# DVE's order in three slots of a cross-attention and expert block: statistics and second norm ahead of the mask products

## The chip, the cores and the metric

One core of one Trainium2 chip. The metric is the device time of one execution in microseconds (us), as the median of several runs. Engines are named as the profile names them: PE (TensorE, with PEld for its weight loads), DVE (VectorE), ACT (ScalarE), POOL (GpSimd), SP (SyncE, which only issues transfers here). L898 is line 898 of the kernel.

## What is computed

2048 tokens of width 256 go through one cross-attention against 512 keys and one feed-forward layer with eight experts, of which each token uses one. Cut to what matters:

```python
def layernorm(x): return (x - mean(x)) / sqrt(var(x) + 1e-5)

# attention, 16 heads of 16, 512 keys
q, k = fq_sym(scaled q per token and head), fq_sym(k)      # rounded to 127 levels
attn = fq_unsigned(softmax(q @ k.T))                       # rounded to 255 levels
x = x + (attn @ fq_sym(v)) @ Wp + bp                       # q, k, v from layernorm(x) and the context

# experts
a = layernorm(x)
idx = argmax(a @ router_w.T)
for e in range(8):                                         # weights rounded to -1, 0, 1
    g, u = act_quant(a) @ wg[e].T, act_quant(a) @ wu[e].T
    y = act_quant(square(relu(g)) * u) @ wd[e].T
    out += where(idx == e, y, 0)
x = x + out
```

## The kernel before, in words

The tokens are cut into 16 tiles of 128 (one token per partition). Each tile passes through attention and then through the experts, and the stages of several tiles are interleaved by hand: while the attention of tile t runs, tile t+1 gets its queries, tile t+2 its first norm (`ahead`, `ahead2`), tile t-1 its projection, second norm and routing (`back1`), tile t-2 its gate and up products (`ffn1`), and tiles t-3 and t-4 their down products (`ffn2`, `ffn3`). Tiles 0 to 3 and 12 to 15 are written out, tiles 4 to 11 are a hardware loop over four tiles at a time; every engine has its own `tile_work(t)` with its own order, and the engines meet in semaphores.

The attention of a tile runs in eight slots `u` = 0 to 7, one per pair of heads, and a slot begins on each engine with that engine's part of the attention. Two banks of scores alternate. For a pair: PE multiplies queries and keys into a bank (`score`, L1355), DVE takes the maximum over 512 keys for the two heads (`maxima`, L898), POOL makes the exponential's bias from it in two small products of 128x2 (`bias`, L692 and then L696, into `nb`), ACT takes the two exponentials out of the bank (`exps`, L560), which frees it for the pair two further on. SP transposes the probabilities by a transfer, and PE multiplies them with the values two slots later. In slot u DVE's maximum is that of pair u + 2, so slots 6 and 7 already serve the next tile.

Behind its attention part each engine does a share of the other stages, in a fixed order. What the change and the prediction touch:

- On DVE: `first_stats`, `first_aggregate`, `first_norm` (L852, L857, L863: the first layer norm, 128x256), `second_stats`, `second_aggregate`, `second_norm` (L1086, L1091, L1096: the second one), and `by_expert` (L1153), the mask product. It multiplies a transposed tile with the transposed expert mask to 128 x (8 x 128) bf16, once for each of two chunks, into `am` (for gate and up) or `hm` (for down), so that the matmuls of all experts add up to each token's own. In slots 2 and 3 it makes `am` behind `query_scaled` and `query_rounded` (L882, L889).
- On POOL: in each slot `bias` comes first, then in slot 0 `hidden_rounded` (L668 into `h_m`, 128x256, then L673 into `h_q`), in slot 4 `hidden_scale` (L740, L743 into `h_scale`) and `second_rstd` (L660, then L662 into `rstd`), which waits for the second aggregate, in slot 3 `result` (L758 into `y`).
- On ACT: in slot 1 the copy of the transposed mask (L504 into `maskT`) stands between the exponentials of two pairs.
- On PE: `down` needs the two chunks of `hm`, its first two parts the first chunk and its last two the second; in slot 5 `turn_first_norm` transposes the first norm behind `gate_up` part 2, in slot 6 `turn_second_norm` the second norm.

Each DVE instruction that uses the result of another waits for it by a semaphore. The first norm's `rstd` is made three slots earlier (slot 1, for slot 4), so only the second norm's is close to its use.

Of the kernel before, what the change touches and what calls it, by code (L numbers as in the profile page):

```python
# [19 lines left out]
def cross_attention_moe(nc, x, ctx_t, wq, wkv, wp, biases, router, w_experts, out):  # L20
# [37 lines left out]
    with ctx:  # L58
# [254 lines left out]
        def shift(tile, by):  # L313
            return tile[0], tile[1] + by

        def number(tile):

            return tile[1] if tile[0] is None else None

        def exists(tile):  # L320

            return tile[0] is not None or 0 <= tile[1] < TILES
# [5 lines left out]
        def after(eng, what, tile, nth=None):  # L328


            if not exists(tile):
                return
            eng.wait_ge(what.sem, what.value(tile, what.per_tile if nth is None else nth))
# [5 lines left out]
        def parity(tile):  # L339

            return tile[1] % 2
# [17 lines left out]
        def carry(eng, name):  # L359


            eng.sem_inc(reached[name], 1)
# [14 lines left out]
        def x2_slot(t):  # L377

            return tile_slot(t, 4)

        def arrived(eng, sems, t):

            p = parity(t)
            fixed = 8 * (t[1] - p) + 16
            eng.wait_ge(sems[p], fixed if t[0] is None else t[0] * 8 + fixed)
# [438 lines left out]
        def _(dve):  # L824
# [25 lines left out]
            def first_stats(t):  # L850
                arrived(dve, x_ln_in, t)
                nc.vector.bn_stats(bn1[:, :], x_ln[:, parity(t), :]).then_inc(bn1_done.sem, 1)  # L852
# [6 lines left out]
            def first_norm(t):  # L859

                after(dve, rstd1_done, t)
                after(dve, lnT1_psum, shift(t, -1))
                nc.vector.tensor_scalar(ln1[:, :], x_ln[:, parity(t), :], mv1[:, 0:1], rstd1[:, :],  # L863
                                        ALU.subtract, ALU.mult).then_inc(ln1_done.sem, 1)
# [28 lines left out]
            def maxima(t, pair):  # L893
                t, pair = unit(t, pair)
                if not exists(t):
                    return
                after(dve, scores_done, t, pair + 1)
                nc.vector.tensor_reduce(s_max[:, pair % 2, :], scores[pair % 2][:, :, :], axis=AX.X, op=ALU.max) \  # L898
                    .then_inc(max_done.sem, 1)
# [138 lines left out]
            def weights_abs(n):  # L1038

                m, e = n % 3, n // 3  # L1040
                dve.wait_ge(got_experts[e], 16)
                nc.vector.tensor_reduce(w_abs[:, m, e:e + 1], raw(n), axis=AX.XY, op=ALU.add,
                                        apply_absolute_value=True).then_inc(w_abs_ready_dve, 1)
# [44 lines left out]
            def second_aggregate(t):  # L1088
                after(dve, bn2_done, t)
                carry(dve, "dve")  # L1090
                nc.vector.bn_aggr(mv2[:, :], bn2[:, :]).then_inc(mv2_done.sem, 1)  # L1091

            def second_norm(t):
                after(dve, rstd2_done, t)
                after(dve, lnT2_psum, shift(t, -1))
                nc.vector.tensor_scalar(ln2[:, :], x2[:, x2_slot(t), :], mv2[:, 0:1], rstd2[:, :],  # L1096
                                        ALU.subtract, ALU.mult).then_inc(ln2_done.sem, 1)
# [39 lines left out]
            def expert_steps(t):  # L1137
                after(dve, mask_done, t)
                nc.vector.tensor_tensor(sel_t[:, :, :], mask[:, :].unsqueeze(1).broadcast_to([P, 2, EXPERTS]),
                                        tab[:, :, :], ALU.mult).then_inc(sel_chain.sem, 1)  # L1140

            def expert_select(t):
                after(dve, sel_chain, t)
                nc.vector.tensor_reduce(sel[:, parity(t), :], sel_t[:, :, :], axis=AX.X, op=ALU.add) \
                    .then_inc(sel_done.sem, 1)
# [30 lines left out]
            def hidden_inverse(t):  # L1176
                after(dve, h_chain, t, 2)
                nc.vector.reciprocal(h_inv[:, :], h_abs[:, :]).then_inc(h_chain.sem, 1)
# [6 lines left out]
            def tile_work(t):  # L1185
                ahead, ahead2, ahead3 = shift(t, 1), shift(t, 2), shift(t, 3)
                back1, ffn1, ffn2, ffn3 = shift(t, -1), shift(t, -2), shift(t, -3), shift(t, -4)
                for u in range(PAIRS):
                    maxima(t, u + 2)
                    if number(t) == 0 and u + 1 < len(ABS_COUNTS):  # L1190
                        first = 3 * ABS_SPLIT + sum(ABS_COUNTS[:u + 1])
                        for n in range(first, first + ABS_COUNTS[u + 1]):
                            weights_abs(n)
                    if u == 0:
                        if exists(ffn2):
                            hidden_inverse(ffn2)
                        if exists(ffn1):
                            expert_steps(ffn1)
                        if exists(ffn2):
                            hidden_factor(ffn2)  # L1200
                        if exists(ffn1):
                            expert_select(ffn1)
                        if exists(ffn3):
                            by_expert(ffn3, 1, hm, hT, hT_done, hm_done, y_psum)
                        if exists(ahead2):
                            first_stats(ahead2)
                    if u == 1:
                        if exists(back1):
                            sums_inverse(back1)
                        if exists(ahead2):  # L1210
                            first_aggregate(ahead2)
                        if exists(back1):
                            heads_normalised(back1)
                        if exists(ahead):
                            query_steps(ahead)
                            query_inverse(ahead)
                    if u == 2:
                        if exists(ahead):
                            query_scaled(ahead)
                        if exists(ffn1):  # L1220
                            by_expert(ffn1, 0, am, aT, aT_done, am_done, gu_psum)
                    if u == 3:
                        if exists(ahead):
                            query_rounded(ahead)
                        if exists(ffn1):
                            by_expert(ffn1, 1, am, aT, aT_done, am_done, gu_psum)
                    if u == 4:
                        if exists(ahead2):
                            first_norm(ahead2)
                        if exists(back1):  # L1230
                            second_stats(back1)
                            second_aggregate(back1)
                    if u == 5:
                        if exists(ffn2):
                            by_expert(ffn2, 0, hm, hT, hT_done, hm_done, y_psum)
                        if exists(back1):
                            second_norm(back1)
                    if u == 6:
                        if exists(back1):
                            input_max(back1)  # L1240
                            input_step(back1)
                            input_inverse(back1)
                    if u == 7:
                        if exists(back1):
                            logit_max(back1)
                        if exists(ffn1):
                            hidden(ffn1)
                        if exists(back1):
                            logit_rank(back1)
                        if exists(ffn1):  # L1250
                            hidden_max(ffn1)
                        if exists(back1):
                            logit_top(back1)
                            expert_mask(back1)
                        if exists(ffn1):
                            hidden_abs(ffn1)
                    if number(t) == 0 and u == WP_AT:
                        output_rows()
                    if t[0] is None and 8 * t[1] + u == W_FROM - 1:
                        weight_steps()  # L1260
                    if t[0] is None and 0 <= 8 * t[1] + u - W_FROM - 1 < 3 * EXPERTS // W_EACH:
                        weights_ternary(W_EACH * (8 * t[1] + u - W_FROM - 1))

            run(dve, tile_work)

            hidden_inverse(THIRD_LAST)
# [354 lines left out]
```

## Time and profile before

| | us |
|---|---|
| median of 3 runs | 389.71 (388.77 to 391.49) |
| the profiled execution, whole | 387.19 |
| its span, first to last instruction | 385.4 |
| mean granted TensorE clock in it | 0.853 |

The rows further below come from that one profiled execution, so sums are made against 387.19. In the page's second part each digit is a fortieth of the span. In a timeline a row is: start, duration, engine, line, operation, output from input, and in brackets how long the engine had stood idle before and what released it. In the chain of work that ended last a row is: start, the time that the piece held the chain, what it was.

### The profile page before, as it was taken

What the parts mean: (1) busy time and instruction counts of PE and PEld (TensorE: products, weight loads), DVE (VectorE), ACT (ScalarE), POOL (GpSimd) and SP (SyncE); (2) the same over time, 40 slices, a digit from 0 to 9 for tenths busy, and PEclk for the clock granted to TensorE, in tenths of its full rate; (3) what the DMA queues carried; (4) which work ended last, traced back from release to release, by engine and by line L of the source; (5) the groups of instructions that cost most, each with busy time, mean ns of one, the idle gap of its engine ahead of it and who ended that gap; (6) DMA issues with size and microseconds to landing.
All of it is one profiled execution on the core that took longest, in us unless ns stands there. A gap on an engine that the chain in (4) does not pass through costs nothing.

```text
span 385.4 us, 9043 instructions
## 1 busy us (share of the span) xinstructions
PE 323.4 (84%) x2466; PEld 183.4 (48%) x2482; DVE 326.7 (85%) x720; ACT 294.5 (76%) x710; POOL 184.6 (48%) x537
## 2 busy tenths in 40 slices
PE   1955798879999989999989999899999898985953
PEld 0552244344545555555455555455555454544632
DVE  5797989998978999898987899989999989883641
ACT  1498698979888889888888788988888988883220
POOL 7331458864434545454544454545464635442322
PEclk9975556559588999898998899989899989897998
DMA  8973567546776968667876657675877786863000
GB/s 250 371 293 57 110 125 116 107 96 118 142 113 120 137 131 151 131 121 147 138 137 136 126 111 152 132 153 115 133 147 134 150 132 106 157 131 68 20 22 27
DMA packets 155746, 50.72 MB, mean 132 GB/s; under 512 B 146429, under 2 KB 153085, under 8 KB 155710
## 3 DMA queue, kind: packets, MB, share of 16 engines
q1 hardware_dynamic: 152990, 43.22, 59.4%
q10 hardware_dynamic: 2720, 7.08, 5.0%
q8 instruction: 15, 0.25, 0.3%
q14 instruction: 21, 0.17, 0.2%
HBM read 12.33 MB, written 2.10 MB: 37 GB/s over the span
## 4 chain that ended last, share of the span: by engine, by line
DVE 25%; PE 23%; ACT 20%; issue 19%; POOL 5%; DMA 4%; ACTq 2%; SPq 1%; DVEq 1%; POOLq 1%
ACT probs L560 13%; DVE s_max L898 12%; PE scores L1355 5%; PE front L1329 3%; POOL nb L696 3%; PE ffn L1478 2%; PE back L1445 2%; ACT w_scratch L499 2%; POOL nb L692 2%; DMA probsT<-probs 2%; PE ffn L1433 2%; DMA wkv_sb<-in_wkv 2%; PE heads_out L1373 2%; PE back L1462 2%; ACTq L490 2%
## 5 line engine op out<-in xcount | busy, mean ns | idle before, releaser
L560 ACT ACTIVATE probs<-scores,nb,q_scale 128x512 uint8<-128x512 f32 x256 | 196.9, 779 | 44.6 <-POOL nb L696 44.1
L898 DVE TENSOR_REDUCE s_max<-scores 128x2 f32<-128x1024 f32 x128 | 155.2, 1213 | 21.7 <-PE scores L1355 20.5
L1355 PE MATMUL scores<-kT,qT 48*128 48x512 bf16 x256 | 87.4, 437 | 22.3 <-ACT probs L560 17.9
L692 POOL TENSOR_TENSOR nb<-s_max,q_nscale 128x2 f32<-128x2 f32 x128 | 33.5, 262 | 136.0 <-DVE s_max L898 122.8
L1355 PEld LDWEIGHTS scores<-kT,qT 48*128 48x128 bf16 x256 | 20.2, 94 | 80.9 <-ACT probs L560 57.9
L1433 PE MATMUL ffn<-gu_w,am 128*128 128x512 bf16 x210 | 54.8, 382 | 1.1 <-issue 0.4
L1373 PEld LDWEIGHTS heads_out<-V,probsT 128*128 128x128 f16 x1024 | 37.6, 98 | 33.9 <-issue 25.1
L560 ACT ACTIVATION_READ_ACCUMULATOR probs<-scores,nb,q_scale 128x1 f32 x256 | 51.4, 201 | 0.0
L1373 PE MATMUL heads_out<-V,probsT 128*128 128x16 f16 x1024 | 46.4, 172 | 3.1 <-DMA probsT<-probs 3.1
L696 POOL TENSOR_TENSOR nb<-nb,ln_levels 128x2 f32<-128x2 f32 x128 | 40.6, 317 | 10.0
L1478 PE MATMUL ffn<-dn_w,hm 128*128 128x256 bf16 x256 | 39.9, 309 | 3.0 <-DVE hm L1153 3.0
L1478 PEld LDWEIGHTS ffn<-dn_w,hm 128*128 128x128 bf16 x256 | 27.1, 111 | 12.2 <-issue 5.5
L1433 PEld LDWEIGHTS ffn<-gu_w,am 128*128 128x128 bf16 x224 | 19.6, 99 | 19.7 <-issue 4.9
L1329 PE MATMUL front<-wq_sb,lnT 128*128 128x256 f32 x64 | 26.6, 513 | 0.0
L1153 DVE TENSOR_TENSOR hm<-maskT,hT 128x1024 bf16<-128x1024 bf16 x32 | 21.6, 682 | 5.7 <-issue 3.5
L1153 DVE TENSOR_TENSOR am<-maskT,aT 128x1024 bf16<-128x1024 bf16 x32 | 21.8, 682 | 3.9 <-ACT maskT L504 3.9
L1445 PE MATMUL back<-wp_sb,attnT 128*128 128x256 f32 x64 | 20.8, 458 | 0.0
L662 POOL TENSOR_TENSOR rstd<-var,minus_half 128x1 f32<-128x1 f32 x32 | 17.8, 556 | 2.5
L765 POOL TENSOR_SCALAR w_raw<-w_raw,w_inv 128x512 f32<-128x512 f32 x24 | 17.5, 740 | 0.0
L504 ACT ACTIVATE qT<-front 128x1024 bf16<-128x1024 bf16 x16 | 16.3, 1019 | 0.9 <-PE front L1339 0.9
L504 ACT ACTIVATE lnT<-front 128x256 f32<-128x256 f32 x16 | 6.3, 392 | 11.2 <-issue 11.2
L1316 PE MATMUL back<-rT,lnT 128*128 128x8 f32 x64 | 10.1, 266 | 5.4 <-ACT lnT L504 5.3
(168 smaller groups left out, 518.3 us busy)
## 6 DMA issues: line engine op xcount, KB each, us to landing
w_raw<-in_w_experts ACTq DMA_DIRECT2D x8, 768.0 KB, 10.1
x_ln<-in_x SPq DMA_DIRECT2D x16, 128.0 KB, 2.3
x_res<-in_x SPq DMA_DIRECT2D x16, 128.0 KB, 2.5
probsT<-probs SPq DMA_TRANSPOSE x128, 3.1
out_x<-y SPq DMA_DIRECT2D x16, 128.0 KB, 1.8
ctxT<-in_ctx_t ACTq DMA_DIRECT2D x1, 512.0 KB, 5.1
wkv_sb<-in_wkv SPq DMA_DIRECT2D x1, 512.0 KB, 6.6
bias_row<-in_biases SPq DMA_DIRECT2D x1, 260.0 KB
```

The costliest lines, as they stand in the source:

```text
L504: nc.scalar.activation(to, bank, func).then_inc(done.sem, 1)
L560: nc.scalar.activation(low[:, j, :, 0], scores[i][:, j, :], ACT.Exp, bias=nb[:, i, j:j + 1], scale=q_scale[:, parity(t), hd:hd + 1], accum ...
L692: nc.gpsimd.tensor_tensor(nb0[:, i, :], s_max[:, i, :], q_nscale[:, parity(t), 2 * pair:2 * pair + 2], ALU.mult) \
L696: nc.gpsimd.tensor_tensor(nb[:, i, :], nb0[:, i, :], ln_levels[:, :], ALU.add) \
L898: nc.vector.tensor_reduce(s_max[:, pair % 2, :], scores[pair % 2][:, :, :], axis=AX.X, op=ALU.max) \
L1153: nc.vector.tensor_tensor(to[:, c, :, :], maskT[:, parity(t), :, :], src[:, c, :].unsqueeze(1).broadcast_to([P, EXPERTS, P]), ALU.mult).th ...
L1329: ins = nc.tensor.matmul(front[:, 0:D], lnT1[:, c, :], wq_sb[:, c, :], start=False, stop=(c == DC - 1))
L1355: last = nc.tensor.matmul(scores[pair % 2][:, j, :], qT[r, parity(t), pair, :], kT[r, pair, :], start=True, stop=True)
L1373: last = nc.tensor.matmul(heads_out[:, hd * HD:(hd + 1) * HD], probsT[:, pair % RING, j * KC + k, :], V[:, k, hd * HD:(hd + 1) * HD], star ...
L1433: last = nc.tensor.matmul(gate_bank(t), am[:, c, e, :], gu_w[:, c, e, :, :].rearrange("p a n -> p (a n)"), start=(i == 0), stop=(i == DC * ...
L1445: nc.tensor.matmul(back[:, 0:D], attnT[:, c, :], wp_sb[:, c, :], start=False, stop=False)
L1478: last = nc.tensor.matmul(ffn[:, 0:D], hm[:, c, e, :], dn_w[:, c, e, :], start=(i == 0), stop=(i == DC * EXPERTS - 1))
```

## The change

Three slots of DVE's `tile_work` change their order; no instruction is added, dropped or altered, and the part behind the loop over the tiles, written out by hand, stays as it was. In slot 0 `first_stats` goes ahead of the mask product for down, in slot 4 the second statistics and their aggregate go ahead of the first norm, in slot 5 the second norm goes ahead of the mask product for down.

```diff
                     if u == 0:
...
                             expert_select(ffn1)
+                        if exists(ahead2):
+                            first_stats(ahead2)
                         if exists(ffn3):
                             by_expert(ffn3, 1, hm, hT, hT_done, hm_done, y_psum)
-                        if exists(ahead2):
-                            first_stats(ahead2)
...
                     if u == 4:
+                        if exists(back1):
+                            second_stats(back1)
+                            second_aggregate(back1)
                         if exists(ahead2):
                             first_norm(ahead2)
-                        if exists(back1):
-                            second_stats(back1)
-                            second_aggregate(back1)
                     if u == 5:
+                        if exists(back1):
+                            second_norm(back1)
                         if exists(ffn2):
                             by_expert(ffn2, 0, hm, hT, hT_done, hm_done, y_psum)
-                        if exists(back1):
-                            second_norm(back1)
```

## Rows read from the trace of the kernel before

**Rows 1.** The page: busy time of each engine, and the granted clock.

```profile
PE 323.4 (84%) x2466; PEld 183.4 (48%) x2482; DVE 326.7 (85%) x720; ACT 294.5 (76%) x710; POOL 184.6 (48%) x537
...
PEclk9975556559588999898998899989899989897998
```

**Rows 2.** The waits: engine, line, released by, us in total, times, longest.

```profile
ACT probs L560 <- POOL nb L696: 44.1, 63, 1.5
```

**Rows 3.** The chain of work that ended last, slots 0 to 4 of tile 8.

```profile
196.94 1.24 DVE s_max L898
...
198.61 0.61 POOL nb L696
...
203.36 0.39 PE scores L1355
...
208.37 1.24 DVE s_max L898
```

**Rows 4.** The timeline of POOL, slots 0 and 1 of tile 8.

```profile
199.19 0.47 POOL L668 TENSOR_SCALAR h_m<-h,h_mul 128x256 f32<-128x256 f32 x1
...
201.05 0.19 POOL L696 TENSOR_TENSOR nb<-nb,ln_levels 128x2 f32<-128x2 f32 x1
```

**Rows 5.** The timeline of DVE, slot 0 of tile 8 and the next maximum.

```profile
198.47 0.68 DVE L1153 TENSOR_TENSOR hm<-maskT,hT 128x1024 bf16<-128x1024 bf16 x1
199.07 0.42 DVE L852 BATCH_NORM_STATS2 bn<-x_ln 128x6 f32<-128x256 f32 x1
199.41 1.21 DVE L898 TENSOR_REDUCE s_max<-scores 128x2 f32<-128x1024 f32 x1
```

**Rows 6.** The timeline of DVE, slot 2 of tile 8.

```profile
203.31 0.41 DVE L882 TENSOR_TENSOR q_s<-front,q_inv 128x256 f32<-128x256 f32 x1
203.64 0.68 DVE L1153 TENSOR_TENSOR am<-maskT,aT 128x1024 bf16<-128x1024 bf16 x1
```

**Rows 7.** The timeline of POOL, slot 2 of tile 8.

```profile
203.83 0.54 POOL L696 TENSOR_TENSOR nb<-nb,ln_levels 128x2 f32<-128x2 f32 x1
```

**Rows 8.** The timeline of ACT: first exponentials of two pairs, tile 8.

```profile
199.24 0.78 ACT L560 ACTIVATE probs<-scores,nb,q_scale 128x512 uint8<-128x512 f32 x1 [1.38 <-POOL nb L696]
...
201.67 0.79 ACT L560 ACTIVATE probs<-scores,nb,q_scale 128x512 uint8<-128x512 f32 x1
```

**Rows 9.** The timeline of DVE, the maximum of pair 3 in tile 9.

```profile
220.86 1.23 DVE L898 TENSOR_REDUCE s_max<-scores 128x2 f32<-128x1024 f32 x1 [0.78 <-PE scores L1355]
```

**Rows 10.** The timeline of DVE, slots 4 and 5 of tile 8.

```profile
209.51 0.40 DVE L863 TENSOR_SCALAR ln<-x_ln,mv,rstd 128x256 f32<-128x256 f32 x1
209.83 0.42 DVE L1086 BATCH_NORM_STATS2 bn<-x 128x6 f32<-128x256 f32 x1
210.41 0.18 DVE L1091 BATCH_NORM_AGGREGATE mv<-bn 128x2 f32<-128x6 f32 x1 [0.16 <-DVE bn L1086]
210.51 1.23 DVE L898 TENSOR_REDUCE s_max<-scores 128x2 f32<-128x1024 f32 x1
211.65 0.68 DVE L1153 TENSOR_TENSOR hm<-maskT,hT 128x1024 bf16<-128x1024 bf16 x1
```

**Rows 11.** The timeline of DVE in the tail: the second norm of the last tile.

```profile
360.70 0.80 DVE L1096 TENSOR_SCALAR ln<-x,mv,rstd 128x256 f32<-128x256 f32 x1 [0.71 <-POOL rstd L662]
```

**Rows 12.** The timeline of POOL in the tail, at the same time.

```profile
360.63 0.72 POOL L758 TENSOR_TENSOR y<-y_part,x 128x256 f32<-128x256 f32 x1
```

**Rows 13.** The timeline of POOL, slots 4 and 5 of tile 8.

```profile
210.46 0.19 POOL L743 TENSOR_TENSOR h_scale<-c 128x1 f32<-128x1 f32 x1
...
210.94 0.55 POOL L662 TENSOR_TENSOR rstd<-var,minus_half 128x1 f32<-128x1 f32 x1
...
212.46 0.25 POOL L696 TENSOR_TENSOR nb<-nb,ln_levels 128x2 f32<-128x2 f32 x1
```

**Rows 14.** Windows, tiles 8 and 13: us, busy by engine, PEclk, DMA share, GB/s.

```profile
196.94:217.54 20.60, 18.27 (x147) 10.08 (x146) 17.75 (x40) 16.77 (x43) 9.54 (x31) 0.92 0.62 127
...
294.36:313.10 18.74, 16.81 (x156) 9.67 (x156) 17.68 (x41) 16.57 (x42) 9.96 (x31) 1.00 0.79 127
```

More of the change, by code:

```diff
@@ L1227, in tile_work @@
                     if u == 4:
-                        if exists(ahead2):
-                            first_norm(ahead2)
                         if exists(back1):
@@ L1232, in tile_work @@
                             second_aggregate(back1)
+                        if exists(ahead2):
+                            first_norm(ahead2)
                     if u == 5:
+                        if exists(back1):
+                            second_norm(back1)
                         if exists(ffn2):
                             by_expert(ffn2, 0, hm, hT, hT_done, hm_done, y_psum)
-                        if exists(back1):
-                            second_norm(back1)
                     if u == 6:
```

## The prediction, made before the change was run

> **What bounds the kernel now.** I read the page first: DVE and PE are both busy for 84 to 85% of the span, POOL for half [rows 1]. Where no engine is full, what waits for what decides, so the waits come next. ACT's exponentials stand 44.1 us for POOL's second small product, the one that makes the bias `nb` [rows 2]: the loop maximum (DVE), two products of 128x2 (POOL), exponentials (ACT), next scores (PE) is bound by latency, and POOL's two instructions are links of it. Then the chain of work that ended last, through one tile of the middle (I call it tile 8: its slot 0 begins with the maximum at 196.94). The chain goes maximum, `nb` at 198.61 for 0.61 us, exponentials, the mask copy, exponentials, scores at 203.36, projection, and to the maximum at 208.37 [rows 3].
>
> That `nb` is the conspicuous link. It takes 0.61 us there, and 0.19 us one slot later [rows 4]. DVE's rows say why: the mask product `hm` runs from 198.47 to 199.15, and `nb` ends 0.07 later [rows 4, 5]. Slot 2 shows the same: mask product from 203.64, `nb` begins 203.83, takes 0.54 and ends 0.05 behind the product [rows 6, 7]. While DVE runs a mask product, a POOL instruction that begins under it ends just behind it. In slot 0 this costs 0.61 - 0.20, about 0.4 us per tile; ACT stood idle 1.38 us for it [rows 8].
>
> It lies on the chain only in some tiles. In tile 8 the exponentials of the next pair begin at 201.67, 0.43 us after their own `nb` had ended (201.05 + 0.19) [rows 4, 8]: they wait for the earlier exponentials, hence for the late `nb`. In the tile after it the maximum of pair 3 stood 0.78 us for PE's scores [rows 9], and the late `nb` is not on the chain. Of the ten tiles that the first edit touches (4 to 13; the others lack either the product or the statistics), four, 5, 8, 10 and 13, have slot 0's `nb` on the chain.
>
> **Slot 0: first_stats ahead of by_expert.** No instruction is added or removed. The statistics push the product back by their issue distance, 199.41 - 199.07 = 0.34 us: it begins at 198.81 instead of 198.47 [rows 5]. `nb` begins at 198.61 and needs 0.20 alone, so it ends at 198.81, just before the product: 0.40 us gained on the first exponential [rows 4, 8]. The statistics' consumer, the aggregate, is in slot 1; the product's consumers are the down matmuls, of which the latter half can come 0.34 us later on PE, ahead of score matmuls that wait for exponentials anyway. Two sides then remain. If the next maximum still begins at 199.41, the whole 0.40 reaches the chain: the following exponentials could go at 201.27 and their own `nb` ends at 201.24. But POOL now has `h_m` (128x256, 0.47 us [rows 4]) ready at the same moment: it follows `nb` and would begin at 198.78, 0.03 us ahead of the product. The trace of before has no mask product that begins just behind a large POOL instruction. The nearest row is in the tail: a norm that begins 0.07 us behind POOL's `y` of 0.72 us takes 0.80 instead of the 0.40 of its like in slot 4 [rows 10, 11, 12]. So POOL went first and held it off for 0.07 + 0.40 = 0.47 of its 0.72 us, two thirds. The same share of `h_m` is 0.31 us (an estimate), which would push the product and the maximum behind it by 0.31 - 0.03 = 0.28 us, and of the 0.40 only 0.12 would remain on the chain, since the next `nb` has no slack in it. Bounds for one such tile: gain 0 (a hold of the whole 0.47) to 0.40 (DVE first). I take 0.12, as POOL's start comes first by the rows: four tiles, 0.5 us. In the tiles that wait for PE the push disappears in that wait (0.78 us [rows 9]).
>
> The Trainium skill's page "SBUF — State Buffer", section "Who interferes with whom", would make less of this edit: DVE and GpSimd share a port pair, whichever starts first has it for the whole instruction and the other "fully blocks". By it the product would wait 0.47 - 0.03 = 0.44 us and the gain of 0.40 would be gone. The tail's row has two thirds of the instruction, so it stays a rival below.
>
> **Slot 4: second statistics and aggregate ahead of the first norm.** Of the order in tile 8 (norm 209.51, statistics 209.83, aggregate 210.41, maximum 210.51 [rows 10]) the sum stays: 0.58 + 0.10 + 0.32 against 0.32 + 0.58 + 0.10; the wait of 0.16 between statistics and aggregate is kept, because nothing is put into it. The aggregate comes 0.32 us earlier. The second statistics wait for ACT's copy of the projection; the row has no idle time before them, and that they now ask 0.32 us sooner I price at nothing (at most 0.32 where the copy is late). For the rest the earlier aggregate is worth nothing: POOL's `rstd` must follow `h_scale`, which ends at 210.65, and the aggregate had ended at 210.59 before [rows 10, 13]. The first norm comes at 210.19, 0.68 us later; its result is transposed on PE only after the third quarter of the gate products, which I price at nothing (the bound is the 0.68 us, should that cover go). SP's queue has no wait that the three edits make late: its next load of `x_ln` waits for the norm of a tile earlier, and its transpose of the hidden tile in slot 1 waits for `h_q`, which POOL makes after the mask product has ended.
>
> **Slot 5: second norm ahead of by_expert.** The norm is free to run at 211.65 if `rstd` has ended: 210.94 + 0.55 = 211.49, so 0.16 us of room, where before the product's 0.60 us stood between [rows 10, 13]. The product then begins at 211.97 and ends at 212.65. POOL's `nb` ended at 212.71 before [rows 13]; now its first half passes with the norm, but the second would begin under the product, and slot 2 has exactly this order (a short instruction of 0.33 us, then the mask product): `nb` ends 0.73 us behind the product's start [rows 6, 7], here 212.70. So this edit gives nothing: one short instruction is not enough cover for two POOL products. That the norm's result is 0.6 us earlier helps nobody: PE transposes it more than a slot later. Bounds: 0.2 us lost to 0.3 us gained per tile (if `nb` slips through); I take 0.
>
> **Sum.** 0.5 us out of the profiled execution, whose time is 387.19 (span 385.4 and 1.8 around it): 386.7. The median of the runs is 389.71, 2.5 above the profiled one, so the forecast in that measure is 389.2. That is no change that can be told: about 1% (3.9 us) is what a measurement of this kernel can tell from none.
>
> **Rivals.**
> - DVE first in slot 0: `h_m` then waits under the product, and all of the 0.40 us stays in four tiles, 1.6 us: 388.1. For it: the starts lie only 0.03 us apart. Against: POOL's is the earlier one. The floor of this case, if all ten tiles profited, is 4.0 us: 385.7.
> - The whole hold, as the page has it: no gain, 389.7. For it: the norm in the tail was held off; against: for two thirds only.
> - Slower: the second norm waits. The first norm now lies over POOL's `h_scale` (210.46 [rows 13]) from 210.19 to 210.59. If the norm holds POOL off, `h_scale` and with it `rstd` come some 0.26 us later, at 211.75; the norm, which needs it at 211.65, stalls about 0.14 us (some 0.04 to wake), and with it product and `nb` of slot 5. It decides from 0.12 us of delay in `rstd`. In the five tiles where slot 5's `nb` is on the chain and the first norm is still there (3, 5, 8, 10, 13) this is 0.7 us: with nothing gained in slot 0, 390.4; in all 13 tiles, 391.5. For it: the room is only 0.16. Against: the norm sits on POOL only if it gets in ahead of two tiny products.
> - TensorE's granted clock falls elsewhere. A tile at 1.00 took 18.74 us, one at 0.92 took 20.60 [rows 14], and the page shows dips scattered over the span [rows 1]. Edits of a few tenths can move them. Two to three tiles changing sides are 3.7 to 5.6 us: 383.6 to 385.5, or 392.9 to 394.8. For it: order changes the pauses on PE; against: nothing says in which direction.
>
> **How the numbers follow.** Forecast 0.42, DVE first 0.20, whole hold 0.12, slower 0.12, clock 0.14 in equal halves. The range from 385.6 to 391.6 reaches from the floor of DVE first to the top of the slower case, and leaves out the clock's 0.14 and little else. Faster by over 1% (under 385.8) is the clock's better half with a little of the floor, 0.10; slower by over 1% the part of its worse half that goes furthest, with a remainder, 0.08; 0.82 between.
>
> **What would show it.** Right: slot 0's `nb` at 0.2 us in tiles 4 to 13 and still 0.7 in 14 and 15; slot 0's mask product stretched or late behind `h_m`, and the maximum after it later by about 0.3 us in tile 8's like; slot 5's `nb` still ending about 0.97 us behind its maximum; slots 2 and 3 as they were. Wrong: `h_m` lying under the product instead (then 1.6 us), a norm in slot 5 with idle time put down to `rstd` (then slower), or `nb` in slot 5 as short as in slot 1 (then I have missed a gain of 0.3 us per tile). If the time moves by over 4 us, the granted clock by tile should show it; if it does not, the whole reading of the chain is wrong.

## The result, and the profile after

The kernel with the change took 385.04 us in the median of 8 runs (380.81 to 386.91), the kernel before, beside it, 390.60 in 8 (387.33 to 395.86). The ratio is 0.986, 95% interval 0.982 to 0.990: faster by some 5.5 us, where 0.5 was forecast, and half a microsecond under the range. Here and below, ratios leave out executions over 1.5% above the fastest of their kernel, medians and ranges leave out none.

The two profiled executions differ by less, 386.52 against 387.19: that of before lies at the low end of its kernel's runs, that of after at the high end. So the size is read from the medians and the experiments, the mechanism from the rows. First the page of the kernel after, the engines' busy time and TensorE's granted clock; from the eleventh digit on, "8" is rarer than in [rows 1] (6 times against 11).

```profile
PE 318.7 (83%) x2466; PEld 180.5 (47%) x2482; DVE 327.0 (85%) x720; ACT 294.4 (77%) x710; POOL 184.8 (48%) x537
...
PEclk9965555657978999999989898999899999897997
```

Slot 0 of tile 8, timelines of DVE, POOL and ACT of the kernel after, which answer to [rows 4, 5, 8]:

```profile
198.01 1.23 DVE L898 TENSOR_REDUCE s_max<-scores 128x2 f32<-128x1024 f32 x1 [0.34 <-PE scores L1355]
...
199.54 0.42 DVE L852 BATCH_NORM_STATS2 bn<-x_ln 128x6 f32<-128x256 f32 x1
199.88 0.68 DVE L1153 TENSOR_TENSOR hm<-maskT,hT 128x1024 bf16<-128x1024 bf16 x1
200.75 1.23 DVE L898 TENSOR_REDUCE s_max<-scores 128x2 f32<-128x1024 f32 x1 [0.20 <-PE scores L1355]
```

```profile
199.68 0.20 POOL L696 TENSOR_TENSOR nb<-nb,ln_levels 128x2 f32<-128x2 f32 x1
199.90 1.00 POOL L668 TENSOR_SCALAR h_m<-h,h_mul 128x256 f32<-128x256 f32 x1
```

```profile
199.91 0.78 ACT L560 ACTIVATE probs<-scores,nb,q_scale 128x512 uint8<-128x512 f32 x1 [0.98 <-POOL nb L696]
```

The bias takes 0.20 us instead of 0.61, and ends just as the product begins. ACT waited 0.98 us, not 1.38: the 0.40 is there. And POOL's `h_m` did not get in ahead of the product. It begins at 199.90, 0.02 us behind it, lies under it and takes 1.00 us instead of 0.47, while the product has its usual 0.68. What I had feared to be given back on DVE was paid by POOL, and this maximum waits for PE's scores, not for the product.

So it goes in tiles 4 to 11, where the two begin within 0.02 us of each other. In tiles 12 and 13 it goes as forecast. Tile 12, POOL and then DVE:

```profile
276.96 0.48 POOL L668 TENSOR_SCALAR h_m<-h,h_mul 128x256 f32<-128x256 f32 x1
```

```profile
277.08 0.90 DVE L1153 TENSOR_TENSOR hm<-maskT,hT 128x1024 bf16<-128x1024 bf16 x1
```

Here `h_m` begins 0.12 us ahead and keeps its 0.48, and the product takes 0.90: it was held off for 0.22 us.

Slots 4 and 5 of tile 8, timelines of DVE and POOL after, which answer to [rows 10, 13]:

```profile
209.88 0.41 DVE L863 TENSOR_SCALAR ln<-x_ln,mv,rstd 128x256 f32<-128x256 f32 x1
210.21 1.22 DVE L898 TENSOR_REDUCE s_max<-scores 128x2 f32<-128x1024 f32 x1
211.35 0.40 DVE L1096 TENSOR_SCALAR ln<-x,mv,rstd 128x256 f32<-128x256 f32 x1
211.67 0.69 DVE L1153 TENSOR_TENSOR hm<-maskT,hT 128x1024 bf16<-128x1024 bf16 x1
```

```profile
210.03 0.31 POOL L743 TENSOR_TENSOR h_scale<-c 128x1 f32<-128x1 f32 x1
...
210.56 0.55 POOL L662 TENSOR_TENSOR rstd<-var,minus_half 128x1 f32<-128x1 f32 x1
...
211.59 0.82 POOL L692 TENSOR_TENSOR nb<-s_max,q_nscale 128x2 f32<-128x2 f32 x1 [0.48 <-DVE s_max L898]
...
212.48 0.19 POOL L696 TENSOR_TENSOR nb<-nb,ln_levels 128x2 f32<-128x2 f32 x1
```

The norm in slot 4 does hold POOL's `h_scale` (0.31 instead of 0.19), but `rstd` ends at 211.11 and the norm of slot 5 needs it at 211.35: no stall. In slot 5 something else happens. The first of POOL's two bias products begins 0.24 us behind the norm, is held, is not let in between norm and mask product, and ends behind both: 0.82 us. The bias is ready at 212.67, 1.24 us behind its maximum, where it was 0.97. In tile 9 of the same profile (POOL again) the first product does slip in:

```profile
231.47 0.21 POOL L692 TENSOR_TENSOR nb<-s_max,q_nscale 128x2 f32<-128x2 f32 x1 [0.47 <-DVE s_max L898]
231.76 0.52 POOL L696 TENSOR_TENSOR nb<-nb,ln_levels 128x2 f32<-128x2 f32 x1
```

There the norm began at 231.23, again 0.24 us ahead: the same distance, and the other outcome. The bias ended 0.97 us behind its maximum, as before the change. Tiles 4, 8 and 10 have the long form, the other seven of tiles 4 to 13 the short one.

### The profile page after: what moved, and what is told of

It reads as the page before. It is cut to its first block, busy times and chain, and to the rows that moved or that the text cites. A ratio compares the mean times of both kernels' runs of the same rounds, so it can differ in the third digit from the quotient of the medians.

```text
span 384.7 us, 9043 instructions
## 1 busy us (share of the span) xinstructions
PE 318.7 (83%) x2466; PEld 180.5 (47%) x2482; DVE 327.0 (85%) x720; ACT 294.4 (77%) x710; POOL 184.8 (48%) x537
## 4 chain that ended last, share of the span: by engine, by line
DVE 25%; PE 25%; ACT 17%; issue 16%; POOL 8%; DMA 6%; SPq 2%; POOLq 1%; DVEq 0%; ACTq 0%
DVE s_max L898 14%; ACT probs L560 12%; PE scores L1355 5%; DMA probsT<-probs 5%; POOL nb L696 3%; PE back L1445 3%; PE ffn L1433 3%; PE front L1329 3%; POOL nb L692 2%; PE scores L1316 2%; PE ffn L1478 2%; PE heads_out L1373 2%; POOL w_raw L765 2%; ACT maskT L504 1%; PE back L1447 1%
## 5 line engine op out<-in xcount | busy, mean ns | idle before, releaser
L692 POOL TENSOR_TENSOR nb<-s_max,q_nscale 128x2 f32<-128x2 f32 x128 | 31.0, 242 | 132.8 <-DVE s_max L898 122.2
L696 POOL TENSOR_TENSOR nb<-nb,ln_levels 128x2 f32<-128x2 f32 x128 | 39.2, 307 | 10.0
L1445 PE MATMUL back<-wp_sb,attnT 128*128 128x256 f32 x64 | 19.9, 442 | 0.0
L668 POOL TENSOR_SCALAR h_m<-h,h_mul 128x256 f32<-128x256 f32 x16 | 12.5, 779 | 11.7 <-DVE h_mul L1182 11.6
```

The costliest lines, as they stand in the source:

```text
L692: nc.gpsimd.tensor_tensor(nb0[:, i, :], s_max[:, i, :], q_nscale[:, parity(t), 2 * pair:2 * pair + 2], ALU.mult) \
L696: nc.gpsimd.tensor_tensor(nb[:, i, :], nb0[:, i, :], ln_levels[:, :], ALU.add) \
L1445: nc.tensor.matmul(back[:, 0:D], attnT[:, c, :], wp_sb[:, c, :], start=False, stop=False)
```

## The experiments

All ratios are to runs of the kernel before taken beside them, with 95% intervals. In the diffs, lines that stay are cut.

**One edit at a time.** Each of the three alone, and the whole change once more beside them.

The first edit alone:

```diff
                             expert_select(ffn1)
+                        if exists(ahead2):
+                            first_stats(ahead2)
                         if exists(ffn3):
                             by_expert(ffn3, 1, hm, hT, hT_done, hm_done, y_psum)
-                        if exists(ahead2):
-                            first_stats(ahead2)
```

> The first edit alone: in slot 0 the first statistics ahead of the mask product, slots 4 and 5 as before. Theory A (the gain is POOL's bias in slot 0, which no longer lies under the mask product): bias 0.2 us instead of 0.6 in tiles 4 to 13, and the whole gain or a little more, 4 to 7 us faster than before, because slot 5's bias is not made worse here. Theory B (the gain comes from slot 5 or slot 4): within 1 us of before. Theory C (any order that moves the work by some tenths moves the dips of TensorE's clock, and the gain is that): each single edit moves the time by some us in either direction, and at an equal mean granted clock the spans are equal.

The second alone:

```diff
                     if u == 4:
+                        if exists(back1):
+                            second_stats(back1)
+                            second_aggregate(back1)
                         if exists(ahead2):
                             first_norm(ahead2)
-                        if exists(back1):
-                            second_stats(back1)
-                            second_aggregate(back1)
```

> The second edit alone: in slot 4 the second statistics and their aggregate ahead of the first norm. Theory A: within 1.5 us of before. Theory B: 3 us or more faster. Theory C: some us in either direction without a change in any wait on the chain.

The third alone:

```diff
                     if u == 5:
+                        if exists(back1):
+                            second_norm(back1)
                         if exists(ffn2):
                             by_expert(ffn2, 0, hm, hT, hT_done, hm_done, y_psum)
-                        if exists(back1):
-                            second_norm(back1)
```

> The third edit alone: in slot 5 the second norm ahead of the mask product. Theory A: slot 5's bias ends 0.97 us behind its maximum as before in most tiles and 1.23 in some, so 0 to 1.5 us slower than before. Theory B: 3 us or more faster, from the earlier second norm. Theory C: some us in either direction.

All three:

> The change as a whole once more, beside its parts on the same chip. All theories: 4 to 7 us faster than before. Theory A: equal to or up to 2 us slower than the first edit alone; theory B: faster than the first edit alone by 3 us or more.

| kernel | median us | ratio | interval |
|---|---|---|---|
| first edit (slot 0) | 382.74 | 0.979 | 0.974 to 0.984 |
| second (slot 4) | 389.97 | 0.995 | 0.991 to 1.000 |
| third (slot 5) | 390.60 | 0.999 | 0.995 to 1.003 |
| all three | 386.51 | 0.987 | 0.981 to 0.992 |

(The kernel before, beside them: 391.59.) Theory A holds, B falls. The first edit is worth more alone, over 8 us where 4 to 7 were expected, than the whole change, and the other two by themselves nothing or nearly so. Theory C falls in its first half: the edits of slots 4 and 5 shift work by tenths too and move the time hardly. One sign of theory A missed: with the third edit alone, slot 5's bias ended 0.97 to 0.98 us behind its maximum in every tile from 4 to 13, and in none 1.23. But 8 us are more than the first edit's floor, 0.40 us in each of ten tiles, 4.0 us. Something multiplies it. Windows from the start of tile 4 to the start of tile 14 (columns as in [rows 14]: the first number behind the stretch is its length, the third from last the granted clock), before and then the first edit alone:

```profile
118.51:313.10 194.59, 178.85 (x1504) 102.13 (x1512) 178.78 (x392) 166.59 (x411) 96.36 (x310) 0.94 0.72 134
```

```profile
119.78:307.16 187.38, 169.52 (x1513) 96.45 (x1510) 178.46 (x391) 166.08 (x411) 96.91 (x310) 1.00 0.74 139
```

The ten tiles are 7.21 us shorter, and the granted clock in them is 1.00 instead of 0.94. The page's clock row of the first edit alone shows it over the span, a nine in every slice from tile 4 to tile 13:

```profile
PEclk9997555557969999999999999999999999897999
```

The mean granted clock of the runs says the same without a profile: 0.847 to 0.875 in the 23 runs of before, 0.879 to 0.900 in the 8 of the first edit. (The second time that the first edit was run, the two met at the edge: 0.850 to 0.876 and 0.875 to 0.892.)

What PE did ahead of a dip, a stretch with a low granted clock: windows of 3.40 us, four of before (the first pair in slots 1 to 4 of tile 8, the second around the start of tile 9), and then of the first edit alone the two that answer to the first pair (at the same distance from the start of the tile):

```profile
200.60:204.00 3.40, 2.10 (x24) 1.22 (x24) 3.08 (x10) 3.34 (x9) 1.59 (x7) 1.00 0.59 116
204.00:207.40 3.40, 3.18 (x11) 2.10 (x10) 2.52 (x4) 2.21 (x6) 2.28 (x6) 0.50 0.58 109
214.30:217.70 3.40, 2.85 (x29) 1.68 (x30) 2.91 (x10) 3.29 (x11) 1.61 (x6) 1.00 0.71 151
217.70:221.10 3.40, 3.40 (x25) 2.06 (x23) 2.62 (x8) 2.04 (x6) 1.66 (x4) 0.50 0.60 115
```

```profile
198.98:202.38 3.40, 2.42 (x26) 1.50 (x27) 3.08 (x10) 2.95 (x7) 1.59 (x7) 1.00 0.56 110
202.38:205.78 3.40, 3.40 (x29) 1.96 (x29) 3.33 (x5) 2.69 (x8) 2.29 (x6) 1.00 0.81 154
```

Before, PE was busy for 2.10 of 3.40 us: it waited 0.35 and 0.37 us for exponentials and 0.60 for the mask copy between them, all behind the late bias. Then the clock fell to 0.50, the lower of the two levels, 1.2 GHz, and stayed there through the projection, on which the next maximum hangs. With the earlier bias the first of these waits is gone, PE was busy for 2.42 us, and no dip followed: 29 matmuls in the second window instead of 11. (The other dip of before stands behind a window with 2.85 us busy, so the busy share of one such stretch doesn't tell by itself whether a dip follows: 2.85 with one, 2.42 without.)

Before has seven dips in tiles 4 to 13, and only this one begins in the middle of a tile. The other six begin at the turn from one tile to the next (from 0.9 us ahead of a tile's start to 0.4 behind it), ahead of slot 0's bias. All profiles together tell the two kinds apart. In the six kernels whose exponentials of slot 0 come late (before, the second and the third edit, and three from further below: the two that fill PE's waits, and the one that puts the exponentials back), 20 dips begin 7.0 to 7.7 us behind a tile's start, in 60 tiles. In the eight with the early ones it is 2, in 80 tiles. Dips at the turn are 20 in the 60 tiles and 19 in the 80. So the dips in the middle follow the late exponentials; why the first edit alone also has hardly any at the turn (0 and 1 in its two profiles) is not shown.

**Which edit takes back what the first gives.** Pairs of edits; nothing new in them, so the diffs are those above.

> Slots 0 and 4 edited, slot 5 as before. Theory D (slot 5's edit costs what the whole change loses against the first edit alone, because POOL's bias there is sometimes held under the norm and the mask product both, 1.23 us instead of 0.97): as fast as the first edit alone, about 0.979 of before. Theory E (slot 4's edit costs it): about 0.987 of before, as the whole change.

> Slots 0 and 5 edited, slot 4 as before. Theory D: about 0.987 of before, with 1.2 us between maximum and bias in slot 5 of some tiles. Theory E: about 0.979.

Slots 0 and 4: 383.60 us, 0.977 (0.971 to 0.982). Slots 0 and 5: 385.55 us, 0.983 (0.977 to 0.989). The order is that of theory D, but the two intervals overlap. Over all runs with the edit of slot 0: without that of slot 5 the ratios are 0.979, 0.977 and 0.974, with it 0.983, 0.986 and 0.987. So it costs some 2 to 3 us in company, though nothing alone.

Theory D's reason for it is not borne out. With slots 0 and 5, no bias of slot 5 in tiles 4 to 13 is held for 1.2 us. Tile 8, POOL:

```profile
209.67 0.22 POOL L692 TENSOR_TENSOR nb<-s_max,q_nscale 128x2 f32<-128x2 f32 x1 [0.40 <-DVE s_max L898]
209.97 0.52 POOL L696 TENSOR_TENSOR nb<-nb,ln_levels 128x2 f32<-128x2 f32 x1
```

All ten end 0.97 us behind their maximum. The long form is only in the two profiles of the whole change, in three tiles of one and two of the other; by these profiles it comes only where slot 4 is edited too. What does go along with the time in the profiles is the number of dips in the ten tiles: 0 and 1 with the first edit, 2 with slots 0 and 5, 4 with slots 0 and 4, 5 and 4 with all three, for 187.4, 187.9, 189.2, 192.2, 192.3 and 192.4 us. These are one or two profiles of each kernel, and slots 0 and 4, which in the median are nearly as short as the first edit, have as many dips there as the whole change. So what takes the 2 to 3 us stays open.

**A mask product moved further, into slot 6.** On top of the first edit, the second norm stays in slot 5 and the product leaves it:

```diff
                     if u == 5:
-                        if exists(ffn2):
-                            by_expert(ffn2, 0, hm, hT, hT_done, hm_done, y_psum)
                         if exists(back1):
                             second_norm(back1)
                     if u == 6:
...
                             input_inverse(back1)
+                        if exists(ffn2):
+                            by_expert(ffn2, 0, hm, hT, hT_done, hm_done, y_psum)
```

> Slot 0 edited, slot 4 as before, and the mask product of slot 5 moved to the end of slot 6, so that nothing but the second norm stands behind the maximum of slot 5. If a mask product behind a maximum costs its bias 0.35 us wherever it stands, slot 5's bias ends 0.63 us behind its maximum instead of 0.97, and the time is 1 to 5 us under the first edit alone, 0.966 to 0.977 of before. If slot 5's bias is not what the next stage waits for, or slot 6 has no room, it is equal to the first edit alone or slower.

388.03 us, 0.990 (0.985 to 0.995): slower by some 5 us than the first edit alone (382.74 and 382.41 in its two groups of runs). Slot 5's bias did what was expected. Timelines of POOL (slot 5), then DVE (slot 6) and ACT (slot 7's exponentials) in its tile 9:

```profile
230.79 0.21 POOL L692 TENSOR_TENSOR nb<-s_max,q_nscale 128x2 f32<-128x2 f32 x1 [0.41 <-DVE s_max L898]
231.08 0.20 POOL L696 TENSOR_TENSOR nb<-nb,ln_levels 128x2 f32<-128x2 f32 x1
```

```profile
233.71 0.69 DVE L1153 TENSOR_TENSOR hm<-maskT,hT 128x1024 bf16<-128x1024 bf16 x1
234.31 1.22 DVE L898 TENSOR_REDUCE s_max<-scores 128x2 f32<-128x1024 f32 x1
```

```profile
236.20 0.78 ACT L560 ACTIVATE probs<-scores,nb,q_scale 128x512 uint8<-128x512 f32 x1 [0.54 <-POOL nb L696]
```

Both halves of the bias are short. But slot 6 had no room: the maximum of slot 7 comes straight behind the product, and ACT stands 0.54 us for its bias. The ten tiles took 195.19 us at a granted clock of 0.97, longer than before at 0.94, so it isn't the clock that this run lost by. The product's place was changed for the better of one link and the worse of the next.

**Filling PE's waits, with DVE's order as before.** A score matmul is issued twice, in the time in which PE waits for the second exponential.

```diff
-                    last = nc.tensor.matmul(scores[pair % 2][:, j, :], qT[r, parity(t), pair, :],
-                                            kT[r, pair, :], start=True, stop=True)
+                    for again in range(2 if j == 0 and pair in (0, 1, 4, 5) else 1):
+                        last = nc.tensor.matmul(scores[pair % 2][:, j, :], qT[r, parity(t), pair, :],
+                                                kT[r, pair, :], start=True, stop=True)
```

> The kernel before, with one score matmul of four pairs in each tile issued twice into the same place (same operands, same result), where PE otherwise stands waiting for the second exponential; DVE's order as before. If a good part of the first edit's 8 us comes from fewer dips of TensorE's granted clock, which follow stretches in which PE waited, this has fewer dips than before (nine between 100 and 345 us in the profile of before, one in that of the first edit) and is 2 to 6 us faster, with slot 0's bias still at 0.6 us. If the gain is only POOL's bias, it is equal to before or up to 3 us slower, the dips as before.

388.44 us against 391.57, 0.993 (0.989 to 0.998). The bias of slot 0 is as late as ever, and the clock over tiles 4 to 13 is 0.96 instead of 0.94, with four dips instead of seven. (Between 100 and 345 us there are nine in before, as the expectation says, but three in the first edit, not one; all three lie outside tiles 4 to 13.) POOL's timeline, tile 8, and the windows:

```profile
199.23 0.60 POOL L696 TENSOR_TENSOR nb<-nb,ln_levels 128x2 f32<-128x2 f32 x1
```

```profile
119.18:312.82 193.64, 183.03 (x1553) 100.56 (x1551) 177.90 (x391) 166.56 (x411) 96.85 (x310) 0.96 0.71 136
```

Matmuls that compute nothing new make the kernel 3 us faster. With three issues instead of two (`range(3 ...)`), and with two issues on top of the first edit:

> The kernel before with the same four matmuls per tile issued three times instead of once, twice the filling of the run with one more. If PE's standing still is what the dips follow, fewer dips again, and 1 to 4 us faster than with one more issue as long as the matmuls fit into the wait (0.35 us); if the rest of the gain cannot be had so, or the matmuls themselves delay the scores, equal to one more issue or slower.

> The first edit together with the four matmuls per tile that are issued twice. If they help the kernel before only by saving dips, they have little to save here: within 1.5 us of the first edit alone, either way. If they help in another way, the 3 us come on top: about 0.972 of before.

Three issues: 388.86 us against 392.16, 0.994 (0.990 to 0.998), with four dips, as with two; the rest of the gain cannot be had so. Two issues with the first edit: 382.32 us, 0.979 (0.973 to 0.984). The first edit alone, beside it:

> The first edit alone a second time, beside the others of this call: 0.974 to 0.984 of before, one to three dips between 100 and 345 us.

382.41 us, 0.974 (0.969 to 0.980), four dips between 100 and 345 us, one of them in tiles 4 to 13, and the clock of tiles 4 to 13 at 0.99 in both. Where dips are rare already, the filling gains nothing that these runs can tell. That fits a help through the clock alone, and speaks against the 3 us coming on top.

**The earlier bias, with the exponentials put back to where they were.** The first edit, and on ACT a copy that nothing uses behind the wait for slot 0's bias:

```diff
+                if pair == 2 and exists(shift(t, -4)) and exists(shift(t, 2)):
+                    nc.scalar.activation(w_scratch[:, :, 0:200], wkv_sb[:, :, 0:200], ACT.Copy)
                 i, s = pair % 2, pair % RING
```

> The first edit, and on ACT a copy of 128x400 elements that nothing uses, directly behind the wait for slot 0's bias and ahead of its exponentials, in tiles 4 to 13: the bias comes 0.4 us earlier as with the first edit, the exponentials 0.35 to 0.4 us later than it, so they are where they were before. DVE's and POOL's order stay those of the first edit. If the gain is the earlier exponential, direct and through the clock, the time goes back to that of before within 2 us, with eight or more dips of the granted clock between 100 and 345 us. If the gain is anything else in DVE's or POOL's new order, it stays within 2 us of the first edit alone.

392.61 us against 392.16: ratio 1.000 (0.995 to 1.005). All of the gain is gone, 10.2 us against the first edit alone beside it. Timelines of POOL and ACT in tile 8:

```profile
204.83 0.20 POOL L698 TENSOR_TENSOR nb<-nb,ln_levels 128x2 f32<-128x2 f32 x1
205.05 1.00 POOL L670 TENSOR_SCALAR h_m<-h,h_mul 128x256 f32<-128x256 f32 x1
```

```profile
205.06 0.54 ACT L556 ACTIVATE w_scratch<-wkv_sb 128x400 bf16<-128x400 f32 x1 [0.97 <-POOL nb L698]
205.51 0.76 ACT L562 ACTIVATE probs<-scores,nb,q_scale 128x512 uint8<-128x512 f32 x1
```

DVE and POOL are in the first edit's order, the bias is early, `h_m` is held as there. Only the exponentials are 0.45 us late, and with that the mean granted clock of its runs is back at 0.855 to 0.872, within the span of before's. In its profile (an execution of 396.77 us, near its longest) nine dips lie in tiles 4 to 13, seven of them in the middle of a tile, where the first edit has none. So the first edit's gain is the first exponential of slot 0 and what hangs on it; anything else in the new order is worth less than the interval, some 2 us.

**How much is direct.** Two tiles of before with little dip in them, 5 and 10 (windows), beside tile 13 in [rows 14]:

```profile
138.14:157.10 18.96, 17.19 (x153) 9.59 (x150) 17.91 (x41) 16.69 (x44) 9.56 (x31) 0.98 0.75 139
...
236.99:255.95 18.96, 17.11 (x153) 9.60 (x151) 17.91 (x41) 16.68 (x44) 9.57 (x31) 0.98 0.70 139
```

Their mean with tile 13's 18.74 is 18.89, ten such tiles are 188.9 us. Before took 194.59 and the first edit 187.38. So by this estimate 5.7 of the 7.2 us are dips that no longer come, and 1.5 us is the shorter chain at full clock.

Two other comparisons give about the same. In the run with two issues, six of the ten tiles (5, 6 and 10 to 13) have no dip; they are 0.27, 0.01, 0.15, 0.25, 0.12 and 0.13 us longer than the same tiles of the first edit, 0.155 in the mean, 1.5 us for ten. And at the same granted clock, 0.96, ten tiles took 193.64 and 194.61 us with the late bias (two and three issues), 192.16 to 192.41 with the early one (slots 0 and 4, and all three edits in two profiles):

```profile
121.69:316.30 194.61, 186.26 (x1593) 104.21 (x1590) 177.37 (x392) 166.90 (x411) 96.45 (x310) 0.96 0.70 135
118.63:310.79 192.16, 175.65 (x1513) 99.34 (x1510) 178.98 (x391) 166.79 (x411) 96.92 (x310) 0.96 0.71 136
```

The first row is that of three issues, the second that of slots 0 and 4. So the second half of theory C, equal spans at an equal clock, falls as well. The profiles of before and of the first edit are both at the low end of their runs; in the first edit's second profile (382.38 us) the ten tiles took 187.94 with one dip, which leaves some 5 us to the dips.

## Why the prediction was wrong, point by point

The 0.5 us failed at two terms of the sum: 0.12 us in four tiles for slot 0, because `h_m` was taken to go first, and nothing for the clock. Slot 5, taken at nothing, lost some of what they gave.

- *What bounds the kernel*: right. The bias of slot 0 under the mask product was a link of the chain, and shortening it by 0.40 us was the first edit's whole gain; putting the exponentials back took it away.
- *Slot 0, who goes first*: wrong in eight of the ten tiles. I took POOL's `h_m` to begin 0.03 us ahead of the product, and so 0.12 of the 0.40 us to remain. In tiles 4 to 11 the two began within 0.02 us of each other, `h_m` took 1.00 to 1.03 us, the product its usual 0.67 to 0.68. In tiles 12 and 13 `h_m` was first, by 0.12 us, and held the product off for 0.22, near the 0.28 of the forecast. The rival "DVE first" had the order right. That its 1.6 us are about the 1.5 that remain when dips are left out is luck: it has 0.40 us in tiles 5, 8, 10 and 13; in the comparison of single tiles above, 5, 10 and 13 gained 0.27, 0.15 and 0.13, and 11 and 12, which were to gain nothing, 0.25 and 0.12. A margin of 0.03 us between two starts that I had each put together from other rows was no ground for a choice.
- *The Trainium skill* ("SBUF — State Buffer", "Who interferes with whom"): the page puts its rule as "Issue order, not op shape, decides who blocks". The trace agrees where one starts clearly first: in tile 8 `h_m`, 0.47 us alone, began 0.02 behind the product and took 1.00, in tile 12 it began 0.12 ahead, kept its 0.48, and the product was the longer one. That the first has the port pair for the whole instruction does not show in the recorded times: in tile 12 the product was held for 0.22 us, where `h_m` had 0.36 to go. That `h_m` would go first in every tile was my error of order and not the page's.
- *The clock as a rival without a direction*: the step that failed most. The sum has the clock at nothing, and I wrote that nothing says in which direction dips move. One row did: a dip in tile 8 stands behind a stretch in which PE waited for exponentials (2.10 of 3.40 us busy, then 0.50), and the edit shortens just that wait. Fewer dips were the likelier side, though the other six dips of before in these tiles gave no such hint. The term, priced at plus or minus 3.7 to 5.6 us, measured some 5 to 5.7 us in one direction for the first edit alone (an estimate, as above), and with it the floor of 4.0 us was passed.
- *Slot 4*: right at nothing to be told, ratio 0.995 alone.
- *Slot 5*: taken as 0 with 0.2 us lost as a bound. In most tiles the bias ended 0.97 us behind the maximum as forecast, in three 1.24, which is 0.27 lost: the norm held the first of the two products, which I had passing with it. The whole change is some 2 to 3 us behind the first edit alone; three such tiles are 0.8 us, and the experiments don't show what the rest is.
- *Slower, by the second norm's wait*: `h_scale` was held as described, by 0.12 us where 0.26 was priced. The stall of 0.14 us did not come: in the kernel after, DVE stood 1.0 us in all for `rstd` ahead of that norm, 0.7 of it in the tail as before and the rest in the first tile:

```profile
L1096 DVE TENSOR_SCALAR ln<-x,mv,rstd 128x256 f32<-128x256 f32 x16 | 6.9, 432 | 1.0 <-POOL rstd L662 1.0
```

What stays open: why the product passes first when both start within 0.02 us; why the bias of slot 5 is sometimes held twice, and only with slot 4's edit; and what slot 5's 2 to 3 us are made of, the held bias or dips at the turn of a tile (the clock over tiles 4 to 13 was 0.96 in both profiles of the whole change and 1.00 and 0.99 in those of the first edit, but no run holds the one still).

The simplest of the fastest versions is the first edit alone: 382.4 to 382.7 us, 2 to 4 us under the whole change. Slots 0 and 4 together, or the first edit with the filling, can't be told from it.

## What to carry to other kernels

Where two engines take turns in getting in each other's way, ask of every place what the small instruction on the chain lies under, and give it as much cover as its whole train of products needs: 0.64 us of it (from the maximum's end at 199.24 to the product at 199.88 in tile 8) were enough for two products of POOL, the norm's 0.32 in slot 5 were not, and a cover that itself holds POOL can make it worse. Test the parts of a reordering one by one, since the best version was one of three edits. And where TensorE's clock dips behind waits, a wait shortened on the chain can count for more than its length, so the clock belongs in the sum with a sign. Look at where in a tile the dips begin: only those behind the wait in question are its own.

## What the runs showed of the hardware

- A POOL instruction of 128x256 that began 0.02 us behind a DVE mask product took 1.00 us instead of 0.47, and the product its usual 0.68. One that began 0.12 us ahead took its 0.48, and the product 0.90.
- A POOL product of 128x2 that began under a DVE norm was let in between the norm and the mask product behind it in tile 9 (0.21 us) and not in tile 8 (0.82 us), at the same distance of 0.24 us from the norm's start. With slot 4 as before it was let in in every tile from 4 to 11 (0.21 to 0.22 us).
- Four matmuls per tile that compute nothing new, issued into PE's waits, raised the mean granted clock over ten tiles from 0.94 to 0.96 and made the kernel 3 us faster.
- Of TensorE's granted clock: 20 falls to 0.50 began 7.0 to 7.7 us behind a tile's start in 60 tiles whose first exponentials of slot 0 came late, 2 in 80 tiles whose came 0.4 us earlier.
- A copy that delayed one exponential per tile by 0.45 us, in ten tiles, cost 10.2 us.
